# Two node passes of a graph network: row normalizing moved to ScalarE, order of copies and roots changed, PSUM for keys and values doubled, last bias moved to GpSimd

**Profiler page.** The page is one execution under the profiler, slowest core; times in us unless marked ns, Lnnn a source line. Parts: engine busy times, 40 slices in busy tenths (PEclk is TensorE's granted clock), DMA queues, the critical chain, the costliest instruction groups (busy, mean ns, idle before and its releaser), DMA issues. The chain is left out here.

```text
span 4571.8 us, 108781 instructions
## 1 busy us (share of the span) xinstructions
PE 4165.2 (91%) x17818; PEld 3191.7 (70%) x17818; DVE 3800.5 (83%) x20658; ACT 2981.0 (65%) x10684; POOL 3159.2 (69%) x2982
## 2 busy tenths in 40 slices
PE   4999999998878999999999998979999999999988
PEld 3887777774546777777777775557777777777755
DVE  5555555557869999999999998879999999999986
ACT  2333333332317889898898896129999999999970
POOL 7677777760058778788787882188888888888840
PEclk9999999999989999999999999989999999999999
DMA  5887887774568888888888884578888888888844
GB/s 163 248 254 240 242 239 240 239 217 137 163 186 262 256 250 262 253 258 257 253 262 257 260 260 126 182 224 258 258 253 259 258 259 258 259 254 258 254 143 153
DMA packets 770799, 1064.69 MB, mean 233 GB/s; under 512 B 111308, under 2 KB 588586, under 8 KB 770135
## 3 DMA queue, kind: packets, MB, share of 16 engines
q0 software_dynamic: 171184, 540.40, 39.6%
q1 hardware_dynamic: 598952, 517.34, 37.4%
HBM read 906.14 MB, written 151.16 MB: 231 GB/s over the span
## 5 line engine op out<-in xcount | busy, mean ns | idle before, releaser
L1446 POOL DMA_INDIRECT e_kv<-kv,src x1664 | 1661.7, 999 | 503.9 <-issue 295.9
L1680 ACT ACTIVATE e_vals<-e_kvj,e_ex 128x65 f32<-128x65 f32 x6572 | 1687.0, 334 | 0.2
L1468 PE MATMUL e_q<-q,e_pick 128*128 x3328 | 1058.8, 400 | 152.3 <-DVE e_logit L1575 103.1
L1575 DVE CUSTOM_DVE_ANT_0 e_kvj<-e_kvj,e_q 128x64 f32<-128x64 f32 x6656 | 1063.5, 215 | 6.6 <-PE e_q L1468 3.1
L153 POOL DMA_INDIRECT rows_x<-x_rows,rows_src x783 | 745.3, 952 | 252.6 <-issue 171.0
L1468 PEld LDWEIGHTS e_q<-q,e_pick 128*128 128x128 f32 x3328 | 580.4, 191 | 441.9 <-issue 377.3
L1563 DVE TENSOR_TENSOR e_kvj<-e_kv,e_e 128x512 f32<-128x512 f32 x1110 | 753.4, 679 | 67.6 <-DMA e_kv<-kv,src 52.0
L1510 PE MATMUL e_sum<-e_vals,e_mask 128*128 128x260 f32 x2536 | 785.2, 391 | 21.2 <-ACT e_vals L1680 10.8
L1458 PE MATMUL e_e<-e_we,e_ea 112*128 112x256 f32 x2220 | 672.3, 384 | 38.5 <-DMA e_ea<-attr_tiles 38.4
L1437 POOL TENSOR_SCALAR e_pick<-e_spots,own 128x512 f32<-128x512 bf16 x416 | 692.4, 1664 | 15.5 <-DMA e_spots<-locals 1.9
L1636 DVE TENSOR_TENSOR acc<-acc,e_sum 128x260 f32 x1602 | 669.1, 418 | 36.7 <-PE e_sum L1510 26.5
(11 more groups left out here) (226 smaller groups left out, 4883.2 us busy)
## 6 DMA issues: line engine op xcount, KB each, us to landing
e_ea<-attr_tiles SPq DMA_DIRECT2D x1110, 112.0 KB
edges<-q SPq DMA_DIRECT2D x277, 256.0 KB
e_made<-edges SPq DMA_DIRECT2D x554, 128.0 KB
e_spots<-locals SPq DMA_DIRECT2D x416, 128.0 KB
q<-attr_tiles SPq DMA_DIRECT2D x277, 112.0 KB
e_kv<-kv,src POOLq DMA_INDIRECT x1664
e_plain<-masks SPq DMA_DIRECT2D x396, 64.0 KB
masks<-q SPq DMA_DIRECT2D x208, 64.0 KB
```

The source lines that it names most:

```text
L1446: e.indirect_dma_start(out=kv[:, u, :], out_offset=None, **rows_of(kv_rows, k["src"][:, i:i + 1])).then_inc(kv_got[u], 16)
L1468: e.matmul(pe_q[i % 2][:, 0:D], pick[:, c, at:at + P], rows, start=True, stop=True).then_inc(q_done, 1)
L1575: dot = e.tensor_tensor_reduce(kvj[:, i % 2, h, 0:C], kvj[:, i % 2, h, 0:C], pe_q[i % 2][:, hs], 1.0, 0.0, ALU.mult, ALU.add, logit[:, j % ...
L1680: by_weight = e.activation(vals[:, n % R, h * HV:(h + 1) * HV], kvj[:, 2 + n % NV, h, :], ACT.Copy, scale=ex[:, b % 2, h, r:r + 1])
```

**Old kernel.**

| what | us |
|---|---|
| time, median of 3 (4563.23 to 4576.3) | 4563.72 |
| profiled execution: its own time | 4573.59 |
| profiled execution: span | 4571.8 |
| first node pass, about | 1060 to 1297 |
| last node pass, about | 4442 to 4571 |
| VectorE in the first pass, 80 us (1110 to 1190): busy | 64.80 |
| TensorE in the same 80 us: busy | 68.53 |
| VectorE reciprocal of 128x1, mean of one | 0.164 |
| load of x1 in the last pass: median from issue to landing | 2.5 |

**Computes.**

```python
x1 = _layernorm(x + _L0_gnn_ref(x, src, dst, edge_weight, W1, b1, W2, b2))
...
    neighbor_emb = segment_sum(edge_val[:, None] * embeddings[edge_src], edge_dst)
    side_emb = (neighbor_emb + neighbor_emb * embeddings) @ W2.T + b2
    out = ego_emb + side_emb
    out = jnp.where(out >= 0, out, LEAKY_SLOPE * out)
    return out / jnp.maximum(jnp.sqrt(jnp.sum(out * out, axis=1, keepdims=True)), EPS)
...
h = relu(_tconv(x1, ...)); g = _tconv(h, ...)      # _tconv: agg + x @ Ws + bs
out = _layernorm(x1 + g)
def _layernorm(x, eps=1e-05):
    m = jnp.mean(x, axis=-1, keepdims=True); v = jnp.var(x, axis=-1, keepdims=True)
    return (x - m) / jnp.sqrt(v + eps)
```

**Change tried.**

`normalize` becomes a ScalarE activation, rows times `rs` plus `by`, where a new VectorE instruction `shift` makes `by = -mean * rs`. In the first pass ScalarE's order per loop is now: copies of turned rows, root of block b-2, square and norm of b-1, normalizing of b-2. On VectorE the bias of keys and values is added for block b-4 (it was b-3), and the small instructions of two blocks alternate. Keys and values get a second PSUM bank, and `o` a third buffer. SyncE's order of stores and loads changes. In the last pass the bias is broadcast to 128 partitions and added to `x1` by GpSimd; the matmul with ones is gone.

```diff
+    def shift(self, e, b):
+        u = b % self.n
+        e.wait_ge(self.inverted, b + 1)
+        e.scalar_tensor_tensor(self.by[:, u:u + 1], self.mv[:, u, 0:1], -1.0, self.rs[:, u:u + 1],
+                               ALU.mult, ALU.mult).then_inc(self.shifted, 1)
...
-        e.tensor_scalar(out, x, self.mv[:, u, 0:1], self.rs[:, u:u + 1], ALU.subtract, ALU.mult).then_inc(self.normal, 1)
+        e.wait_ge(self.shifted, b + 1)
+        e.activation(out, x, ACT.Identity, bias=self.by[:, u:u + 1], scale=self.rs[:, u:u + 1]).then_inc(self.normal, 1)
...
-        self.psum = [[ph.psum("proj0")], [ph.psum("proj1"), ph.psum("proj2")]]
+        self.psum = [[ph.psum(f"proj{half}{n}") for n in range(2)] for half in range(2)]
...
 # first node pass, vector
                     if in_range(b - 1):
                         leaky(b - 1)
-                    if in_range(b - 3):
-                        project.add_bias(e, b - 3, 0)
+                    if in_range(b - 2):
+                        tools.invert(e, b - 2)
+                    if in_range(b - 4):
+                        project.add_bias(e, b - 4, 0)
                     if in_range(b - 1):
-                        residual(b - 1)
+                        floor(b - 1)
+                    if in_range(b - 2):
+                        tools.shift(e, b - 2)
+                    if in_range(b - 1):
+                        flip(b - 1)
                     if in_range(b - 4):
                         project.add_bias(e, b - 4, 1)
                     if in_range(b - 1):
-                        normalized(b - 1)
+                        residual(b - 1)
 # first node pass, scalar
-                for b in range(B + 3):
-                    if b >= 3:
+                for b in range(B + 4):
+                    if in_range(b - 3):
                         project.cols_free(e, b - 3)
                         turn_x.copy(e, b - 3)
...
                         turn_y.copy(e, b)
+                    if in_range(b - 2):
+                        tools.root(e, b - 2)
                     if in_range(b - 1):
...
                         e.activation(ss[:, u:u + 1], ss[:, u:u + 1], ACT.Sqrt).then_inc(norm_done, 1)
-                        tools.root(e, b - 1)
+                    if in_range(b - 2):
+                        n = b - 2
+                        if n >= 3:
+                            e.wait_ge(x1_stored[n % 3], 16 * (n // 3))
+                            e.wait_ge(turn_x.turned, n - 2)
+                        tools.normalize(e, n, x1[:, n % 3, :], o[:, n % 3, :])
...
 # last node pass
-        self.bias = room[0:1, 2 * n + KD * D:2 * n + KD * D + D]
+        self.bias = room[:, 2 * n + KD * D:2 * n + KD * D + D]
-        e.dma_start(self.bias, self.b_table).then_inc(self.w_got, 16)
+        e.dma_start(self.bias, self.b_table.to_broadcast([P, D])).then_inc(self.w_got, 16)
...
+            @block.gpsimd
+            def _(e):
+                e.wait_ge(w_got, 32)
+                for b in range(B):
+                    u = b % NODE_AHEAD
+                    e.wait_ge(block_got[u], 32 * (b // NODE_AHEAD + 1))
+                    e.tensor_tensor(x1[:, u, :], x1[:, u, :], bias, ALU.add).then_inc(biased, 1)
...
-                    e.matmul(to, ones[:], bias, start=False, stop=False)
+                    e.wait_ge(biased, b + 1)
                     e.matmul(to, k["ident"][:], x1[:, u, :], start=False, stop=True).then_inc(rest_done, 1)
...
                     for b in going:
-                        normalize(b)
+                        tools.shift(e, b)
...
             @block.scalar
-                for b in range(B):
-                    tools.root(e, b)
+                for i in range(len(pairs) + 1):
+                    for b in pairs[i - 1] if i else []:
+                        if b >= N:
+                            e.wait_ge(out_stored[b % N], 16 * (b // N))
+                        tools.normalize(e, b, y[:, b % N, :], rows[:, b % N, :])
+                    for b in pairs[i] if i < len(pairs) else []:
+                        tools.root(e, b)
```

More of the change, by code:

```diff
@@ L697, in __init__ @@
         self.rs = ph.sb("rs", [P, n])
+        self.by = ph.sb("by", [P, n])
         self.eps = ph.sb("eps", [P, 1])
-        self.eps_set, self.stats_done, self.spread_done, self.root_done, self.inverted, self.normal = (
-            ph.sem(n) for n in ("eps_set", "stats_done", "spread_done", "root_done", "inverted", "normal"))
+        self.eps_set, self.stats_done, self.spread_done, self.root_done, self.inverted, self.shifted, self.normal = (
+            ph.sem(n) for n in ("eps_set", "stats_done", "spread_done", "root_done", "inverted", "shifted", "normal"))
     def set_eps(self, e):
@@ L724, in invert @@
         e.reciprocal(self.rs[:, u:u + 1], self.rs[:, u:u + 1]).then_inc(self.inverted, 1)
+    def shift(self, e, b):
[3 more added lines that the diff above has]
+                               ALU.mult, ALU.mult).then_inc(self.shifted, 1)
     def normalize(self, e, b, out, x):
         u = b % self.n
-        e.wait_ge(self.inverted, b + 1)
-        e.tensor_scalar(out, x, self.mv[:, u, 0:1], self.rs[:, u:u + 1], ALU.subtract, ALU.mult).then_inc(self.normal, 1)
+        e.wait_ge(self.shifted, b + 1)
+        e.activation(out, x, ACT.Identity, bias=self.by[:, u:u + 1], scale=self.rs[:, u:u + 1]).then_inc(self.normal, 1)
 class Turn:
@@ L792, in multiply @@
         lo, hi = self.PARTS[half]
-        banks = self.psum[half]
-        to = banks[b % len(banks)][:, 0:hi - lo]
+        to = self.psum[half][b % 2][:, 0:hi - lo]
         if b == 0:
@@ L797, in multiply @@
         e.wait_ge(self.turn.copied, b + 1)
-        if b >= len(banks):
-            e.wait_ge(self.added[half], b - len(banks) + 1)
+        if b >= 2:
+            e.wait_ge(self.added[half], b - 1)
         e.matmul(to, self.turn.cols[:, b % 2, 0, :], self.w[:, 0, lo:hi], start=True, stop=False)
@@ L810, in add_bias @@
                 e.wait_ge(self.rows_stored[b % 2], 16 * (b // 2))
-            e.tensor_tensor(self.rows[:, b % 2, :], self.psum[0][0][:], self.bias[:, lo:hi], ALU.add).then_inc(self.added[0], 1)
+            e.tensor_tensor(self.rows[:, b % 2, :], self.psum[0][b % 2][:], self.bias[:, lo:hi], ALU.add).then_inc(self.added[0], 1)
         else:
@@ L826 @@
 class FirstRows:
-    BEGIN, SPARE = 3, 13
+    BEGIN, SPARE = 3, 14
     def __init__(self, ph, t, own_table, ring):
@@ L867, in node_pass_resnorm @@
         y, o, o2, proj_rows, x1 = (first.spare[:, lo * D:hi * D].rearrange("p (u c) -> p u c", u=u) for lo, hi, u in (
-            (0, 2, 2), (2, 4, 2), (4, 6, 2), (6, 10, 2), (10, 13, 3)))
+            (0, 2, 2), (2, 5, 3), (5, 7, 2), (7, 11, 2), (11, 14, 3)))
         ss = ph.sb("ss", [P, 2])
@@ L884, in _ @@
             def _(e):
-                for b in range(B + 3):
-                    if b >= 3:
+                for b in range(B + 4):
+                    if in_range(b - 3):
                         project.store_cols(e, b - 3)
[L888 to L891, removed]
+                    if in_range(b - 4):
+                        project.store(e, b - 4)
                     if b + first.BEGIN < B:
@@ L895, in _ @@
                         first.load(e, b + first.BEGIN)
+                    if in_range(b - 2):
+                        n = b - 2
+                        e.wait_ge(tools.normal, n + 1)
+                        e.dma_start(x1_table[n * P:(n + 1) * P, :], x1[:, n % 3, :]).then_inc(x1_stored[n % 3], 16)
                 project.all_stored(e)
@@ L939, in sum_up, with floor @@
                 def sum_up(b):
-                    u = b % 2
                     e.wait_ge(lin_done, b + 1)
-                    if b >= 2:
-                        e.wait_ge(tools.normal, b - 1)
-                    e.tensor_tensor(o[:, u, :], lin[u][:, 0:D], own[:, b % NODE_AHEAD, :], ALU.add).then_inc(summed, 1)
+                    if b >= 3:
+                        e.wait_ge(tools.normal, b - 2)
+                    e.tensor_tensor(o[:, b % 3, :], lin[b % 2][:, 0:D], own[:, b % NODE_AHEAD, :], ALU.add).then_inc(summed, 1)
                 def leaky(b):
-                    u = b % 2
                     e.wait_ge(summed, b + 1)
-                    e.scalar_tensor_tensor(o2[:, u, :], o[:, u, :], LEAKY, o[:, u, :], ALU.mult, ALU.max).then_inc(leaked, 1)
-                def residual(b):
+                    e.scalar_tensor_tensor(o2[:, b % 2, :], o[:, b % 3, :], LEAKY, o[:, b % 3, :], ALU.mult, ALU.max).then_inc(leaked, 1)
+                def floor(b):
                     u = b % 2
@@ L954, in residual, with flip @@
                     e.tensor_scalar(ss[:, u:u + 1], ss[:, u:u + 1], NORM_EPS, None, ALU.max).then_inc(floored, 1)
+                def flip(b):
+                    u = b % 2
                     e.wait_ge(floored, b + 1)
                     e.reciprocal(ss[:, u:u + 1], ss[:, u:u + 1]).then_inc(flipped, 1)
+                def residual(b):
+                    u = b % 2
```

(23 more changed lines are left out.)

**Predicted.** A ring of engine waits bounds the first pass; cutting it leaves TensorE as limit. From 4563.72 us, 33 us go there, less about 1 us for the deeper pipeline, and 3 us in the last pass: 4529 us, between 4512 and 4547.

**After the run.** Change in run time: -1.2%.

The kernel after takes 4513.29 us (median of 4, 4512.66 to 4517.67), the kernel before 4567.95 us in the same comparison. The ratio is 0.9876, with a 95% interval of 0.9861 to 0.9891: 1.24% faster, about 57 us (54.7 us between the medians), where 35 us (4563.72 to 4529) had been forecast.

A forecast was written before the change was run, and what follows sets the result against it.

The forecast's parts named there:

- The ring: First node pass: ScalarE, VectorE and TensorE wait for one another, no engine is full, and a block takes 4.82 us.
- its two cuts: First pass: ScalarE's copies go ahead of its roots, and the bias addition comes one block later, allowed by the second PSUM bank.
- TensorE then runs without its wait: 4.82 - 0.68 = 4.14 us a block: First pass: without its 0.68 us wait for ScalarE's copy, TensorE becomes the limit at 4.14 us a block.
- the 33 us forecast: First pass: 49 times TensorE's 0.68 us wait goes, less about 1 us for a pipeline one block deeper.
- the limit of 3.97 us: First pass, VectorE's block: loses its 0.60 us wait and 0.41 us normalizing, gains a shift of about 0.16 us.
- the second limit: Last pass: load of x1 to the load two pairs later takes 8.95 us; loses 0.6 to 0.7, regains about 0.45.
- the 3 us: Last pass: gain counted for 24 pairs with the 0.69 us bias matmul gone, zero to 12 us possible.
- The feared way to slower: First and last pass: some 147 Identity/Sqrt table switches at 1.28 us would add 188 us; chance of slower 0.03.

**Why the forecast had the right sign and too small a size.**

The change made the kernel 1.24% faster (ratio 0.9876, 0.9861 to 0.9891), about 57 us, of which 45.8 us lie in the first node pass; 35 us had been forecast. The main cause: there a ring of waits (ScalarE's copy, TensorE's product for keys and values, VectorE's bias addition, statistics, ScalarE's root, next copy) held all engines; adding that bias one block later, with a second PSUM bank and with the other edits of the loop (root and normalizing of an older block, small instructions of two blocks in turn), cuts the ring, and TensorE runs without a stop, 3.865 instead of 4.82 us a block. Of the 22 us that the forecast lacked, about 13 are the first pass, 6 the last pass and 2.5 a pass that was not in the sum.

- **The ring: right, and one of its two cuts.** The forecast had the ring cut by the later bias addition and by ScalarE's copies going ahead of its roots. With only the addition put back one block earlier in the kernel after, a block took 4.89 us; with only the second bank taken away, 4.925 us: each by itself loses the whole gain of the pass. The late addition and the bank alone, in the kernel before, brought 0.37 of the 0.95 us. The order of copies and roots counts for nothing: with the root ahead of the copies again a block took 3.86 us.

- **The step that failed: "TensorE then runs without its wait: 4.82 - 0.68 = 4.14 us a block".** It runs at 3.865 us. The forecast priced a stop of TensorE at its wait for the copy, 0.68 us, and took the rest of the 4.82 us for its work. But the wait in the profile is only the time without any matmul in flight; a stop also costs the end of the last matmul and a slower start of the next one, which overlap their neighbours in an unbroken stream. In the timeline of the first pass before and after, the last queries' matmul and those for keys and values that follow it, with the weight load of the first (start us, us, engine, line):

```profile
1182.25 0.59 PE L801 MATMUL n_proj<-rows_x,n_x_cols 128*128 128x256 f32 x2
...
1183.52 0.30 PEld L800 LDWEIGHTS n_proj<-rows_x,n_x_cols 128*128 128x128 f32 x2 [1.08 <-ACT n_x_cols L749]
1183.52 1.12 PE L800 MATMUL n_proj<-rows_x,n_x_cols 128*128 128x512 f32 x2 [0.67 <-ACT n_x_cols L749]
...
1184.48 1.02 PE L801 MATMUL n_proj<-rows_x,n_x_cols 128*128 128x512 f32 x2
```

```profile
1182.22 0.59 PE L807 MATMUL n_proj<-rows_x,n_x_cols 128*128 128x256 f32 x2
...
1182.44 0.41 PEld L806 LDWEIGHTS n_proj<-rows_x,n_x_cols 128*128 128x128 f32 x2
1182.65 1.02 PE L806 MATMUL n_proj<-rows_x,n_x_cols 128*128 128x512 f32 x2
...
1183.51 1.02 PE L807 MATMUL n_proj<-rows_x,n_x_cols 128*128 128x512 f32 x2
```

  From start to start it is 1.27 us with the stop and 0.43 us without, a loss of 0.84 us where the profile's wait is 0.67; the next start comes after 0.96 instead of 0.86 us. Together 0.94 us. In the stream the weights are loaded 0.21 us ahead of their matmul; at the stop that load waits for the same copy and comes only with it, which may be the 0.10 us. It holds across kernels: those that stop TensorE once a block have, as period less wait, 4.14 (before), 4.15 (kernel before with late bias and bank), 4.14 (kernel before with ScalarE normalizing, 5.92 - 1.78), 4.06 (kernel after with one bank) and 4.13 us (kernel after with the early addition); those that never stop it take 3.865. So a stop cost 0.2 to 0.3 us beside its wait, here 13 us over the pass (the 33 us forecast against 45.8). The Trainium skill, TensorE: Matmul & The Clock Gate, section "Step-by-step: what each phase is for", states that in a stream the drain of one matmul overlaps the fill of the next, and that one alone can't hide it; for the end of the last matmul (0.59 us where 0.43 pass to the next start) these rows agree.

- **VectorE's load: no part in it.** The forecast had also counted on VectorE, to the limit of 3.97 us a block, by its freed 0.41 us. That sum was too high, since it took all of a block but that one wait for VectorE's work: after the change VectorE was busy for 72.17 of 80 us, 3.49 us a block. With VectorE normalizing again in the first pass the block still took 3.865 us, the kernel 4514.13 us; with the normalizing moved to ScalarE and nothing else, a block took 5.92 us and the kernel was 1.2% slower, since the activation then stood inside the ring.

- **The last pass: the second limit was right, the 3 us hung on the clock.** The forecast gave the removed bias matmul only 3 us, because a ring from one load of x1 through product, statistics, normalizing and store to the load two pairs later took 8.95 us and would fall to about 8.75 (0.65 us off, 0.45 us back). It measured 105.5/12 = 8.79 us. But the 8.95 us came from one stretch at a granted clock of 1.00, and the mean over the pass before was 112.2/12 = 9.35 us, since in another stretch (4520 to 4545 us) the clock was 0.78. Before, TensorE was busy for 106.15 of 112 us there and its clock set the time: 106.2, 112.2 and 117.1 us in three profiles of the same code, at clocks of 1.00, 0.94 and 0.90. After, TensorE was busy for 74.36 of 105 us, and five profiles took 105.2 to 109.8 us. So of the 6.7 us between this pair of profiles most is the clock that the kernel before happened to get: against its profile at full clock 0.7 us are left, and the means of the three and the five differ by 5 us. A further 2.8 us went ahead of the first normalizing (10.9 to 8.1 us from the first product), where the clock was 0.70 before and 0.79 after.

- **That loads bind the pass after** was shown by issuing them ahead of the stores: 1.72 us a block, kernel 4491.82 us, ratio to the kernel before 0.9827 (0.981 to 0.9844), the lowest found. The same exchange in the kernel before left its last pass at 101.7 us, so with the loads first in both kernels the change takes 19 us off that pass (101.7 to 82.5 us, at clocks of 0.99 and 0.98): the ring of loads had hidden most of what its edits are worth there. With VectorE normalizing and the loads first it is 86.7 us, so ScalarE's normalizing has about 4 of the 19 us.

- **Not foreseen: the hidden node pass**, the one between the two attention convolutions, uses the same code for keys and values and so has the second bank too; it went from 154.4 to 151.9 us, and to 153.1 with one bank.

- **The feared way to slower**, a function table load at each switch between Identity and Sqrt, did not come: the first and the last pass after have one table load each (1.28 us, at 1057.85 and 4397.70 us), as before the change. The Trainium skill, ScalarE: Activation LUTs, section "Table sets: the hidden batching unit", says that identity is in every set; that agrees.

What stays open: how the 0.58 us a block of the first pass that the late addition alone does not bring divide between the older block's root and normalizing, the small instructions of two blocks in turn and SyncE's order; and why the clock of the last pass differs between profiles of the same code.

**What to carry to other kernels.**

When engines wait for one another in a ring, ask of each edit whether it takes something out of the ring or only off an engine: here a 0.41 us instruction off VectorE was worth nothing, and the same instruction put into the ring cost 1.1 us a block, while one addition moved one block later, with a bank to allow it, carried the gain. For a TensorE that will no longer stop, take the period from starts of matmuls in a stretch without stops, not from the period less the wait, which was 0.2 to 0.3 us too long here for each stop. Where a queue issues stores and then loads, see whether the load really has to wait for the store's data: exchanging the two took the kernel after from 4513.29 to 4491.82 us, and the kernel before, where TensorE set the pace of that pass, down by about 10 us. And before an edit is judged by what it brings, see whether another limit lies just under it: the same edits of the last pass brought 0.7 to 7 us, by the clock of the profile taken, while the ring of loads stood, and 19 us once it was cut.

**What the runs showed of the hardware.**

- TensorE's granted clock fell for stretches even where TensorE was busy nearly all the time. In the last pass before it was 1.00 from 4453 to 4500 us (45.11 of 47 us busy), 0.93 in the next 20 us (18.54 busy), 0.78 from 4520 to 4545 us (24.98 of 25 us busy) and then 1.00 again; with the bias matmul put back it was 0.66 over the first 22 us of the pass, all of them busy. As its two levels are 1.2 and 2.4 GHz, such a mean is a mixture of both.
- GpSimd's addition of 128x256 took 0.72 us in the median (0.91 at most in the kernel after), and some VectorE instructions that ran beside it took longer. With the loads first, two divisions take 0.76 us where GpSimd is idle, and 1.29 us where its addition had just begun:

```profile
4417.25 0.76 DVE L1061 TENSOR_TENSOR n_rows<-acc,n_rec 128x256 f32<-128x256 f32 x2
...
4423.69 0.78 POOL L1206 TENSOR_TENSOR q<-q 128x256 f32<-128x256 f32 x1 [0.85 <-DMA q<-x_rows]
4423.80 1.29 DVE L1061 TENSOR_TENSOR n_rows<-acc,n_rec 128x256 f32<-128x256 f32 x2
```

  The Trainium skill, SBUF — State Buffer, section "SBUF: two separate sides", states that a VectorE instruction with two inputs in SBUF and a GpSimd instruction that reads SBUF exclude each other for a whole instruction. The division reads two, and its delay of 0.53 us is near the 0.67 us that the addition still had to run; the statistics read one input, and two of them took 0.74 us at 4425.67 us beside an addition, as they did elsewhere (0.41 us for one at 4415.87 us). That agrees.
- An activation of 128x256 from SBUF with scale and bias took 0.60 us, ScalarE's copies of the same size out of PSUM 0.37 to 0.39 us on average.
